# Graph network kernel: new order of the input loads, conv1 of the second pair in split precision, last result in halves, new instruction sequences

## The edit

On SyncE's queue the second pair's tokens and both its adjacencies go ahead of conv2's first taps, and graph 1's adjacency comes in two halves over two queues. GpSimd issues the casting loads of hh and ih later, and the accumulating one of ih later, and a casting load of conv1's weight is new. conv1 of the second pair becomes three passes with split weight (it was one f32 matmul). The second unit of the first pair is normalised on ScalarE, with a shift from VectorE, where VectorE did it. The last graph's update gate, gated change, result and store come in two halves, one stored by SyncE and one by ScalarE's queue. The sequences of TensorE, ScalarE and VectorE are rearranged throughout.

```diff
@@ SyncE
+            def load_second_half():
+                sp.dma_start(adjT_sb[:, 0, 1, 1], adjT[1][:, 1]).then_inc(adj_half_loaded, 16)
...
             load_x(0)
             load_adj(0)
+            load_second_half()
             sp.dma_start(W_sb, W).then_inc(W_loaded, 16)
+            load_x(2)
+            load_adj(2)
+            load_adj(3)
             load_conv2(0)
-            load_x(2)
             sp.dma_start(mid_raw[:, :], mid).then_inc(mid_loaded, 16)
             load_conv2(1)
-            load_adj(2)
-            load_adj(3)
...
-            for q in range(GRAPHS):
+            for q in range(GRAPHS - 1):
...
+            t, c, inside = last_half(0)
+            sp.wait_ge(x2T_ready, GRAPHS)
+            sp.dma_start(out[GRAPHS - 1][:, inside], x2T[:, t, c]).then_inc(stored, 16)
...
@@ GpSimd
+            def cast_w1():
+                pool.dma_start(w1H[:, :], mid[:, 0:D]).then_inc(w1_cast, 16)
...
             vectors()
-            high_weights()
+            cast_w1()
             rstd(1, var0, var0_ready, rstd0, rstd0_ready)
             shifts(2, mv0, rstd0, rstd0_ready, shift0[:, 1], shift0_late)
+            high_weights()
             rstd(0, var1, var1_ready, rstd1, rstd1_ready)
-            ih_rest()
             hh_rest()
             rstd(1, var1, var1_ready, rstd1, rstd1_ready)
             shifts(2, mv1, rstd1, rstd1_ready, shift1[:, :], shift1_ready)
+            ih_rest()
...
@@ TensorE
-                last = pe.matmul(P_c1[t][:, c], w1, hT[:, t, c], start=True, stop=True)
+                if t == 0:
+                    last = pe.matmul(P_c1[t][:, c], w1, hT[:, t, c], start=True, stop=True)
+                else:
+                    pe.wait_ge(w1_low, 1)
+                    pe.wait_ge(hTL_ready, u + 1)
+                    last = passes(P_c1[t][:, c], w1H[:, :], w1L[:, :], hTH[:, t, c], hTL[:, t, c], True, True)
...
             attention_weights()
             degrees(0)
-            spare(1)
             neighbours(0)
-            spare(1)
             degrees(1)
             neighbours(1)
...
             project(0)
+            spare(1)
+            project(1)
+            spare(1)
+            spare(1)
             tap_sum(0)
+            degrees(2)
             tap_sum(1)
             tap_sum(2)
-            project(1)
             tap_sum(3)
+            degrees(3)
             tap_sum(4)
...
             hidden_state(1)
             project(2)
-            messages(0)
             conv1(0)
             conv1(1)
+            messages(0)
+            residual(0)
             messages(1)
-            residual(0)
...
-            hidden(0, 0)
...
             conv2_parts(0, 19, 20)
+            hidden(0, 0)
+            features(0)
...
@@ ScalarE
+            def last_update_gate(h):
+                t, c, inside = last_half(h)
+                act.wait_ge(up_full, 3)
+                act.activation(tz[:, t, c], P_up[GRAPHS - 1][:, c], ACT.Tanh, bias=gate_b[:, 1:2], scale=0.5).then_inc(tz_ready, 1)
+
+            def store_last():
+                t, c, inside = last_half(1)
+                act.wait_ge(x2T_ready, GRAPHS + 1)
+                act.dma_start(out[GRAPHS - 1][:, inside], x2T[:, t, c]).then_inc(stored_last, 16)
...
             conv2_high(0)
-            hh_weights()
             front(2)
             conv2_high(1)
-            ih_weights()
             conv2_high(2)
             conv2_high(3)
             conv2_high(4)
+            normalise(1, x1, rstd1, shift1_pair0, shift1_first, n1, n1_ready[1])
...
             conv1_out(0)
+            hh_weights()
             elu(2)
-            residual(0)
             diff_high(0)
             conv2_high(5)
+            ih_weights()
...
-            update_gate(3)
+            last_update_gate(0)
+            last_update_gate(1)
+            store_last()
...
@@ VectorE
             mask(0)
+            mask(1)
             scores(0)
-            mask(1)
...
             moments(2, st0, mv0)
+            mask(2)
             variance(1, mv0, var0, var0_ready)
-            mask(2)
+            mask(3)
             attended(0)
-            mask(3)
             attended(1)
...
             statistics1(0)
+            kinds(1)
             statistics1(1)
-            kinds(1)
             moments(0, st1, mv1)
+            conv2_low(0)
             moments(1, st1, mv1)
-            conv2_low(0)
             variance(0, mv1, var1, var1_ready)
             scores(2)
             conv2_low(1)
+            second_shifts()
             leaky(1)
             normalise(0, x1, mv1, rstd1, rstd1_ready, n1, n1_ready[0])
             leads(1)
-            normalise(1, x1, mv1, rstd1, rstd1_ready, n1, n1_ready[1])
+            w1_rest()
...
-            gated(3)
-            result(3)
+            last_gated(0)
+            last_gated(1)
+            last_result(0)
+            last_result(1)
```

More of the change, by code:

```diff
@@ L60, in bass_gnn_kernel @@
         w1 = mid_raw[:, 0:D]
+        w1H = sb("w1H", [128, D], F32R)
+        w1L = sb("w1L", [128, D], F32R)
         w_ms = mid_raw[:, D:D + MS]
@@ L181, in bass_gnn_kernel @@
         stored = sem("stored")
+        stored_last = sem("stored_last")
         ident_set = sem("ident_set")
@@ L194, in bass_gnn_kernel @@
         w2_high = sem("w2_high")
+        adj_half_loaded = sem("adj_half_loaded")
+        w1_cast = sem("w1_cast")
+        w1_low = sem("w1_low")
         w2_low = sem("w2_low")
@@ L305, in tokens, with last_half @@
             return q // 2, slice(N * (q % 2), N * (q % 2 + 1))
+        def last_half(h):
+            t, c = tokens(GRAPHS - 1)
+            inside = slice(h * N // 2, (h + 1) * N // 2)
+            return t, slice(c.start + inside.start, c.start + inside.stop), inside
         def graph_blocks(q):
@@ L749, in _ @@
             spare(1)
+            spare(1)
+            late_spare(1)
+            spare(1)
             late_spare(1)
@@ L779, in _ @@
             common_low(0, 3, 4)
-            hidden(0, 0)
             common_low(0, 4, 5)
+            common_low(0, 5, 6)
+            common_low(0, 6, 7)
+            common_low(0, 7, 8)
+            common_low(0, 8, 9)
             conv2_parts(0, 9, 10)
@@ L796, in _ @@
             conv2_parts(0, 19, 20)
+            hidden(0, 0)
+            features(0)
             conv2_parts(0, 20, 21)
-            features(0)
+            hidden_state(2)
+            hidden(0, 2)
             conv2_parts(0, 21, 22)
             conv2_parts(0, 22, 23)
-            hidden_state(2)
+            distances(0)
             conv2_parts(0, 23, 24)
+            hidden(0, 1)
+            messages(2)
             conv2_parts(0, 24, 25)
-            distances(0)
+            conv1(2)
+            messages(3)
             conv2_parts(0, 25, 26)
[L806 to L809, removed]
+            aggregate(0)
+            aggregate(1)
             common_high(1, 0, 1)
@@ L815, in _ @@
             common_high(1, 5, 6)
-            aggregate(0)
-            aggregate(1)
-            hidden(0, 2)
             common_high(1, 6, 7)
+            nmp_gate(0, 2)
+            features(1)
+            conv_gate_high(0, 2)
+            nmp_gate(0, 0)
+            conv_gate_high(0, 0)
             common_high(1, 7, 8)
+            conv2_parts(1, 9, 10)
+            conv_gate_low(0, 0)
+            conv_gate_high(1, 0)
+            distances(1)
             common_high(1, 8, 9)
-            features(1)
-            nmp_gate(0, 1)
[L824 to L833, removed]
-            conv_gate_high(0, 1)
[L835 to L843, removed]
+            conv2_parts(1, 10, 11)
+            common_low(1, 0, 1)
+            common_low(1, 1, 2)
+            conv2_parts(1, 11, 12)
+            conv_gate_low(1, 0)
+            nmp_gate(0, 1)
+            common_low(1, 2, 3)
+            common_low(1, 3, 4)
+            conv_gate_high(0, 1)
             common_low(1, 4, 5)
             common_low(1, 5, 6)
+            conv_gate_low(0, 2)
+            conv2_parts(1, 12, 13)
+            conv_gate_high(1, 2)
+            conv2_parts(1, 13, 14)
+            conv_gate_low(0, 1)
+            conv_gate_low(1, 2)
+            conv2_parts(1, 14, 15)
             common_low(1, 6, 7)
-            conv_gate_low(1, 0)
+            common_low(1, 7, 8)
+            conv2_parts(1, 15, 16)
+            common_low(1, 8, 9)
+            conv2_parts(1, 16, 17)
             conv_gate_high(1, 1)
[L849 to L852, removed]
             conv_gate_low(1, 1)
@@ L865, in _ @@
             conv2_parts(1, 24, 25)
+            aggregate(2)
+            aggregate(3)
             conv2_parts(1, 25, 26)
@@ L874, in _ @@
             conv_gate_low(3, 0)
+            nmp_candidate(2)
             nmp_candidate(3)
-            nmp_candidate(2)
+            conv_gate_high(3, 2)
             conv_gate_high(2, 2)
             conv_gate_low(2, 2)
+            conv_gate_low(3, 2)
             hidden_update(2)
-            conv_gate_high(3, 2)
-            conv_gate_low(3, 2)
             nmp_update(2)
```

(93 more changed lines are left out.)

33 lines of the change are left out of this document (11 added, 22 removed).

## What the kernel has to compute

```python
h = relu(layernorm(x))
# layer 1: attention over the neighbours, with a score per row
hw = h @ W;  s = hw @ (a1 + a2);  e = leaky_relu(s, 0.2)
att = softmax(where(adj > 0, e[:, None], -9e15), axis=-1)
x = x + elu(att @ hw)
h = relu(layernorm(x))
# layer 2
c = relu(bn1(conv1d(h.T, conv1_w, 1 tap)))
c = bn2(conv1d(c, conv2_w, 17 taps, pad 8))
x_conv = relu(c + h.T).T
s = h @ w_se.T + b_se                      # 3 values per token
A = exp(-squared_distances(s))             # mask of ones
x_nmp = A @ relu(h @ w_msg.T + b_msg)
r, z, n = gru_gates(concat(x_conv, x_nmp) @ w_ih.T, h @ w_hh.T)
x = x + (1 - z) * n + z * h
```

## The kernel as it stood

| | |
|---|---|
| time, median of 3 | 72.84 us (72.41 to 73.15) |
| the profiled execution: its own time, and its span | 72.47 us, 70.9 us |
| spans of the cores | 70.0 to 70.9 us |
| TensorE busy | 64.3 us, 91% |
| VectorE busy | 49.7 us, 70% |
| ScalarE busy | 41.4 us, 58% |
| GpSimd busy | 14.4 us, 20% |
| granted TensorE clock | 1.0 on the profiled core |

### One profiled run, no edit

The page is one execution under the profiler, slowest core; times in us unless marked ns, Lnnn a source line. Parts: engine busy times, 40 slices in busy tenths (PEclk is TensorE's granted clock), DMA queues, the critical chain, the costliest instruction groups (busy, mean ns, idle before and its releaser), DMA issues.

```text
span 70.9 us, 1766 instructions; the slowest of 8 cores (70.0 to 70.9 us)
## 1 busy us (share of the span) xinstructions
PE 64.3 (91%) x461; PEld 59.8 (84%) x461; DVE 49.7 (70%) x185; ACT 41.4 (58%) x95; POOL 14.4 (20%) x38
## 2 busy tenths in 40 slices
PE   0899999998999998999999999999999999999700
PEld 0999899997995897999999789989999999889600
DVE  0043388559999779998940999992867861979860
ACT  0520752445997949923579993669745833853700
POOL 3955967160059200006100000000000000000000
PEclk9999999999999999999999999999999999999999
DMA  0794999991000893000000000000000000022022
GB/s 0 196 212 149 266 320 279 312 274 47 0 0 5 114 177 42 9 5 0 5 0 0 0 0 0 9 0 0 0 0 0 9 0 0 5 74 74 0 74 79
DMA packets 3034, 4.85 MB, mean 68 GB/s; under 512 B 336, under 2 KB 1872, under 8 KB 3024
## 3 DMA queue, kind: packets, MB, share of 16 engines
q1 hardware_dynamic: 2016, 3.08, 14.9%
q0 software_dynamic: 576, 1.18, 8.2%
q10 hardware_dynamic: 432, 0.47, 3.8%
HBM read 4.21 MB, written 0.52 MB: 67 GB/s over the span
## 4 chain that ended last, share of the span: by engine, by line
PE 62%; DMA 15%; SPq 6%; DVE 5%; issue 4%; ACT 4%; DVEq 0%; ACTq 0%
DMA adjT_sb<-adjT 15%; PE bank L442 9%; PE bank L443 9%; PE bank L444 9%; PE bank L599 4%; PE bank L600 3%; PE bank L608 3%; PE bank L522 3%; PE bank L556 3%; PE bank L544 2%; PE bank L711 2%; PE bank L702 2%; PE bank L703 2%; PE bank L638 2%; SPq L332 2%
## 5 line engine op out<-in xcount | busy, mean ns | idle before, releaser
L449 PE MATMUL bank<-ident 128*128 128x128 f32 x54 | 10.0, 339 | 2.0 <-POOL ident L359 2.0
L449 PEld LDWEIGHTS bank<-ident 128*128 128x128 f32 x54 | 9.1, 249 | 2.0 <-issue 1.9
L442 PE MATMUL bank<-diffH,w2H 128*128 128x256 f32 x34 | 9.8, 287 | 0.0
L443 PE MATMUL bank<-diffH,w2L 128*128 128x256 f32 x34 | 9.6, 283 | 0.0
L444 PE MATMUL bank<-diffL,w2H 128*128 128x256 f32 x34 | 9.6, 283 | 0.0
L414 POOL TENSOR_TENSOR rstd<-var,minus_half 128x4 f32<-128x4 f32 x4 | 4.4, 1111 | 17.3 <-DVE var L1170 17.3
L442 PEld LDWEIGHTS bank<-diffH,w2H 128*128 128x128 f32 x34 | 6.4, 189 | 0.1
L443 PEld LDWEIGHTS bank<-diffH,w2L 128*128 128x128 f32 x34 | 6.4, 189 | 0.0
L444 PEld LDWEIGHTS bank<-diffL,w2H 128*128 128x128 f32 x34 | 6.4, 189 | 0.0
L924 ACT ACTIVATE h<-x_sb,shift,rstd 128x128 f32<-128x128 f32 x8 | 3.4, 482 | 3.6 <-DVE shift L1184 3.6
L599 PE MATMUL bank<-oddH,w2H 128*128 128x256 f32 x18 | 4.6, 291 | 0.2 <-issue 0.2
(11 more groups left out here) (177 smaller groups left out, 196.7 us busy)
## 6 DMA issues: line engine op xcount, KB each, us to landing
adjT_sb<-adjT SPq DMA_DIRECT2D x3, 256.0 KB, 9.9
w_raw<-conv SPq DMA_DIRECT2D x1, 576.0 KB, 10.0
w_raw<-conv SPq DMA_DIRECT2D x1, 512.0 KB, 7.5
out<-c SPq DMA_DIRECT2D x4, 128.0 KB, 2.0
ihH<-ih POOLq DMA_DIRECT2D x1, 384.0 KB, 6.1
ihL<-ih POOLq DMA_DIRECT2D x1, 384.0 KB, 5.1
adjT_sb<-adjT ACTq DMA_DIRECT2D x1, 256.0 KB, 7.3
x_sb<-tokens SPq DMA_DIRECT2D x1, 256.0 KB, 8.2
```

What stands on the lines that cost most here:

```text
L442: pe.matmul(result, wH, mH, start=start, stop=False, skip_group_check=shared)
L443: pe.matmul(result, wL, mH, start=False, stop=False, skip_group_check=shared)
L449: pe.matmul(P_hT[0][:, 0:128], ident[:, :], ident[:, :], start=True, stop=True)
```

## On the chip

The kernel now needs 3.2% less time.

The kernel takes 70.06 us (median of 4, 70.00 to 70.14) against 72.62 us before (median of 4, 72.1 to 73.15), ratio 0.9675 with a 95% interval of 0.9629 to 0.9722: 2.4 us faster by the ratio. The forecast was 71.2 us with a range down to 70.4. Some executions of any of these kernels are slower, with a lower granted clock on a few cores, and the ratios leave them out.

A forecast was written before the change was run, and what follows sets the result against it. It took a load-held chain through all engines, then TensorE alone, as the bound: 72.84 - 1.4 (masks) - 0.2 (ScalarE) - 0.1 (conv1) + 0.1 (stalls) = 71.2 us, range 70.4 to 72.4.

The forecast's parts named there:

- the masks' loads end the critical wait: First stage, second pair's masks: loaded before conv2's taps, the second attended sum starts near 14.8 us instead of 16.24, saving 1.4 us.
- were done well ahead of need: First stage: conv2's taps land later, but their tap sums were claimed early enough for this to cost nothing.
- a part for which the forecast had 0.2: Dense stage's start: ScalarE takes one normalisation and puts off two weight copies, claimed to save 0.2 us more.
- The forecast's 1.6 us for the start: First conv2 product: earlier through the masks' loads, 1.4 us, and ScalarE's normalisation and put-off weight copies, 0.2 us.
- the dense stage nets zero: From the first conv2 product on: 0.1 us saved by conv1's three passes, against 0.1 us of small new stalls.
- the forecast's 0.1 us: Dense stage, conv1 of the second pair: three passes in place of one f32 matmul, claimed to save 0.1 us.
- 0.1 us of new stalls: Dense stage: the new order was claimed to add small stalls, a loss of 0.1 us.
- 10.00 of 10.00 us busy: Dense stage, stretches shown: TensorE fully busy from the first conv2 product, so an earlier start should carry to the end.
- the last result in halves counts zero: After the last matmul: four short operations in place of two longer ones, counted as zero gain.
- hh's low parts after TensorE wants them: Risk: hh's low parts start after conv1's output and may land late; a stall of 2 us or more gives some 73.8 us.
- Tap sums too late: Risk: conv2's taps land too late for their sums, ahead of VectorE's statistics; a 2 us stall or more gives some 73.8 us.

## Looking back

### Why the forecast had the way right and the size wrong

**The main cause.** The kernel is 2.4 us faster by the ratio, and most of it is an earlier start of the dense row of conv2 products: 25.44 us instead of 27.30 (medians of the eight cores in the profiled executions), 1.86 us. Behind it TensorE works almost without a pause to the end, so that all of it carries over: this row took 39.06 or 39.07 us in three kernels that left it as it was, though their starts lay up to 0.6 us apart. This start needs two things together. With the old load order put back into the new kernel it took 71.5 and 71.7 us, and in the profiled execution (72.9 us, some tenths of it one slow core's and its own) the start fell back to 27.54 us. With the new load order alone put into the old kernel it took 1.008 of the time before. Neither the loads nor the sequences make the gain alone.

**Step: the masks' loads end the critical wait, worth 1.4 us.** This is the step that failed, in two ways. The wait was real: in the kernel before VectorE's last mask ran at 15.90 us, its sum at 16.24, and ScalarE's operand had been ready at 14.73.

First, the loads alone don't end it. The forecast read ScalarE's operand as fixed at 14.73 us, but it comes through graph 1's projection on TensorE, and that stood behind three tap sums of conv2, whose data the same change makes later. With the loads alone, on the slowest core, the tap sums waited until 13.69 us, the projection ran at 15.10, and the sum at 16.32: nothing gained there, and 0.4 us in the median of the cores. The forecast dismissed this in half a sentence (the sums "were done well ahead of need"), and kept it only as a risk for VectorE. The new sequence has the projection ahead of the tap sums. With that one move added to the new load order the sum started at 14.70 us.

Second, its end was not worth 1.4 us to TensorE. From graph 1's neighbour matmuls to the second pair's, TensorE has 9.66 us of its own work, tap sums and spare matmuls. In the kernel before five of the eight cores took just these 9.66 us, and the other three 9.74 to 10.14: the late mask and sum hardly held TensorE there. The lateness reached TensorE behind them, where it waited for VectorE, as on core 4 of the kernel before (start us, us, instruction, wait):

```profile
10.91 1.12 PE L502 MATMUL bank<-maskT,h 128*128 128x258 f32 x4
...
20.57 1.04 PE L502 MATMUL bank<-maskT,h 128*128 128x258 f32 x4
21.79 1.11 PE L502 MATMUL bank<-maskT,h 128*128 128x258 f32 x4 [0.18 <-DVE w2L L1272]
```

From the second pair's neighbours (20.57) to the first conv2 product it took 6.96 us in the median of the cores before, and 6.19 on every core once the loads, the projection and the weight copies were moved. By these rows, an estimate, all the lateness of VectorE and ScalarE together cost about 0.8 us there, not 1.4.

**What stood behind the load.** With the new load order and the projection moved the start came only 0.6 us earlier (26.71 us) and the total was 0.9965 of the time before (0.9923 to 1.0008). Putting off hh's and ih's copies on ScalarE moved the start to 26.36 us, 0.35 more; that is a part for which the forecast had 0.2, together with the normalisation moved to ScalarE, which was not tried by itself. But it moved hh's first matmuls too, 0.7 us of work that had filled TensorE's time until conv2's differences were there, and TensorE paused 0.55 us in their place, so that the total stayed at 0.9977. The new kernel fills that time with four more low parts of the common sum. And through both steps TensorE reached the second pair's neighbours no earlier, at 20.17 and 20.16 us: its own sequence, tap sums and spare matmuls back to back, held it. With five spare pairs moved ahead of the tap sums, their number unchanged, they started at 20.18 still, and the chain of waits was TensorE alone, as it is in the new kernel from 1.96 us on. The Trainium skill, page Perfetto Trace Analysis, section Tensor Engine Instruction (MATMUL, LD_WEIGHTS), says that TensorE's queue reorders only to a limited degree, weight loads ahead of matmuls in flight; the trace agrees in that the projection waited behind tap sums that it did not need.

The new kernel gets the rest in two ways. It begins that row earlier: with graph 1's adjacency in halves, its mask moved up and no spare between, its neighbour matmuls start at 9.75 us, against 10.52 in the old kernel with the new loads, the projection, the copies and the spares moved, and the second pair's 0.55 us earlier. This is read from traces; neither the halves nor VectorE's new order was undone by itself. And conv1 stands ahead of the messages: with that undone the new kernel took 70.51 us instead of 70.06, start 25.95 us. The four parts, 0.6, 0.35, 0.55 and 0.5 us, come to 2.0 us for the 1.86 measured. Each is a difference of two profiled executions, and these vary: two other kernels with all of the new first stage started the row at 25.69 and 25.88 us, so the gain at the start is 1.4 to 1.9 us by these three, and the third part is the least certain. The forecast's 1.6 us for the start came near by a path that the runs don't bear out, which is luck, and it had nothing for the last two parts.

**Step: the dense stage nets zero.** It was 39.06 us long before and is 38.50 us now, 0.56 us less. conv1 of the second pair in three passes took 0.69 us where one f32 matmul had taken 0.86, here first in the kernel before, then in the new one (the last line of each is what follows conv1):

```profile
39.04 1.02 PE L544 MATMUL bank<-hT,mid_raw 128*128 128x512 f32 x2
39.90 0.61 PE L556 MATMUL bank<-mid_raw,hT 128*128 128x131 f32 x4
```

```profile
38.87 0.39 PE L468 MATMUL bank<-hTH,w1H 128*128 128x512 f32 x1
39.10 0.39 PE L469 MATMUL bank<-hTH,w1L 128*128 128x512 f32 x1
39.33 0.40 PE L470 MATMUL bank<-hTL,w1H 128*128 128x512 f32 x1
39.56 0.61 PE L587 MATMUL bank<-mid_raw,hT 128*128 128x131 f32 x4
```

That is 0.17 us, so the forecast's 0.1 us was fair. The Trainium skill, page FP8 and Floating Point Precision, section TensorE Precision Notes, counts four passes for true FP32; an estimate from that, three of the four, would be 0.65 of those 0.86 us, and the trace's 0.69 lies near it. The forecast then set 0.1 us of new stalls against it, and this sign was wrong: the new order has fewer gaps between matmuls, 0.4 us less in all. From start to start, 17 steps of the row exceed the usual step of their kind by more than 0.03 us before, and 10 after. The forecast had read 10.00 of 10.00 us busy as no room. That count can't show it, because a matmul's recorded time (0.28 us) overlaps the next one's start (0.12 us later), so a gap of 0.1 us leaves no idle time in it. With the old sequences and the f32 matmul back in this stage the new kernel took 71.40 us, 1.3 more, of which about 0.6 is a pause that only this kernel had.

**Step: the last result in halves counts zero.** It is worth about 0.1 us: from the start of the last matmul to the end of the span 4.13 us before, 4.03 after, and 4.09 in the new kernel with that one part whole again; four kernels with halves had 3.87 to 4.03, seven without 4.07 to 4.14. Times alone (70.37 us whole, 70.06 in halves, with overlapping intervals) don't settle it.

**The risks.** hh's low parts after TensorE wants them: no such wait in the new kernel. Tap sums too late: this was the one that mattered, though on TensorE and not, as the forecast had it, on VectorE.

By terms the traces give 1.86 + 0.56 + 0.10 = 2.5 us, and the medians 72.62 - 70.06 = 2.56. The forecast had 1.6, 0.0 and 0.0. The term that it missed by most is the dense stage, the next the start.

### What to carry to other kernels

A late step on one engine is worth only what the limiting engine waits for it: compare the time that this engine needs for its own work up to the point where it needs the result. When a load is the last wait of a step, follow each other operand of that step through its engines with the new order of loads, since what is loaded later may stand ahead of it in some engine's sequence; a reordering of loads and one of instructions are one change, and what is moved away must not have been the filler of a wait. A busy share of 100% from overlapping matmul records does not exclude many gaps of 0.1 us; compare start to start. Spare matmuls may cost time once the waits around them go, since they then stand in the critical chain; what leaving some out would give was not tried.

### What the runs showed of the hardware

The time is the slowest core's, and what makes a core slow here can be a single load. In the kernel before graph 1's mask started between 9.29 and 10.47 us over the cores. In two kernels between the old and the new the core with the latest one, at 10.03 and at 10.32 us, was also the one with the longest span (70.9 and 71.2 us where the medians were 70.2 and 70.6), and TensorE waited 0.51 and 1.25 us for it there. With the adjacency in halves over two queues all eight lay between 7.70 and 8.46 us in the kernel after. In two other kernels with these halves they lay between 7.65 and 9.24 and between 7.91 and 9.46 us, so the spread did not go away. The median mask came earlier, at 8.10 to 8.95 us in the five kernels with halves and 9.22 to 9.51 in the six without. That the halves are the reason was not tested apart from VectorE's new order.
